# Stores of a bilinear interaction split into even and odd rows on two issuing queues

## The chip, the cores and the metric

The kernel runs on all 8 cores of one Trainium2 chip. Every core runs the same program on its own share of the data, and no core talks to another. The metric is the device time in microseconds (us) of the slowest core. The profile is one execution, and where it shows one core it is core 6, the slowest of that execution, unless another is named.

A core has five engines with an instruction stream each: TensorE (PE in the profile; its weight loads are PEld), VectorE (DVE), ScalarE (ACT), GpSimd (POOL) and SyncE (SP). Data moves between the device memory and the core's on-chip memory through 16 DMA engines. A transfer is issued by an instruction on one of the engines' streams and goes into that engine's DMA queue; SPq is SyncE as an issuer of transfers.

## The reference

For each of 2048 rows there are 32 fields of 64 numbers. For each pair of fields (i, j) with i < j there is a 64 x 64 matrix. The output is the product of field i with the pair's matrix, multiplied element by element by field j:

```python
i_idx, j_idx = jnp.triu_indices(32, k=1)          # 496 pairs
v_i = feature_emb[:, i_idx, :]
v_j = feature_emb[:, j_idx, :]
proj = jnp.einsum('bpd,pde->bpe', v_i, bilinear_W)
return proj * v_j                                  # 2048 x 496 x 64, float32
```

## The kernel before

A core takes a quarter of the rows (512, four tiles of 128) and half of the 64 output columns of all 496 pairs. It reads 8.19 MB and writes 32.51 MB. The pairs are cut into 8 chunks of equal width, 62 pairs or 1984 columns each. A **step** is one chunk for one tile: 32 steps, s = 0 to 31, chunk by chunk (c = s // 4) and tile by tile (t = s % 4). Each step fills one stage, a buffer of 128 rows by 1984 float32 numbers, and each stage is stored by one transfer of 992 KB (1.016 MB). There are 16 stage buffers (`STAGES`), used in turn.

In a step, TensorE multiplies (line 203) into three PSUM slots, one unit of work after another, and VectorE multiplies each unit by field j into the stage (lines 243 and 252) and counts it in `unit_done`; a step has three units. The weights of TensorE's products are the transposed fields. They come for two steps at a time: TensorE transposes into `turn_bank` (line 187, "turn p"), and ScalarE copies that into one of five `xT` buffers (line 169, "copy p"), p = 0 to 15. Copy p holds what steps 2p and 2p+1 need. Turn p is issued two steps early, inside step 2p-2, after that step's first unit, and it waits until copy p-2 is done.

SyncE issues all transfers. First come the loads: two small weight loads (line 129), four tiles of x (line 125) and one large load of the remaining weights, 2976 KB (line 135, `rest_loaded`). Then come the 32 stores in order (line 145). Before store s it waits for two things: that store s-2 has landed (`IN_FLIGHT` is 2, semaphore `stored`, line 143), so that at most two stores are under way, and that step s is computed (line 144). After the last store it waits for the last two to land (line 149):

```python
if s >= IN_FLIGHT:
    f = s - IN_FLIGHT
    sp.wait_ge(stored[f % STAGES], 16 * (f // STAGES + 1))
sp.wait_ge(unit_done, UNITS * (s + 1))
sp.dma_start(out_v[c, t, :, :], stage[:, s % STAGES, :]).then_inc(stored[s % STAGES], 16)
```

ScalarE does nothing but the 16 copies. VectorE waits before step s, from step 16 on, until the store that used its stage buffer has landed (line 235).

Of the kernel before, what the change touches and what calls it, by code (L numbers as in the profile page):

```python
# [10 lines left out]
def bilinear_interaction_kernel(  # L11
# [23 lines left out]
    TILES = B // ROWS  # L35
    DUOS = F // 2
    CHUNKS = DUOS // 2
    STEPS = CHUNKS * TILES
# [3 lines left out]
    XT_PAIRS = 5  # L42
    STAGES = 16
    IN_FLIGHT = 2
    FIRST_WS = 2
    W_COLS, CHUNK_COLS = w.shape[2], out.shape[2]

# [10 lines left out]
    def place_of(c, field):  # L58

        fields = chunk_fields(c)  # L60
        return sum(pairs_of(f) for f in fields[:fields.index(field)])
# [5 lines left out]
    def unit_of(c, k):  # L67

        low, high = c, DUOS - 1 - c
        if k == 2:  # L70
            spans = [(2 * high + 1 - half, 0, pairs_of(2 * high + 1 - half)) for half in range(2)]
        else:
            spans = []
            for half in range(2):
                n = pairs_of(2 * low + half)
                first = (n + 1) // 2
                spans.append((2 * low + half, 0, first) if k == 0 else (2 * low + half, first, n))
        return [(half, field, p, q) for half, (field, p, q) in enumerate(spans) if q > p]

    UNITS = 3  # L80

    def halves_through(half, s, k):

        return sum(half == h for b in range(s + 1) for j in range(UNITS if b < s else k + 1)
                   for h, _, _, _ in unit_of(b // TILES, j))
# [6 lines left out]
    out_v = out.rearrange("c (t b) n -> c t b n", b=ROWS)  # L92

    with ExitStack() as ctx:
        def sb(name, shape, dt=fp32):
            return ctx.enter_context(nc.sbuf_tensor(name, shape, dt))

        def sem(name):
            return ctx.enter_context(nc.semaphore(name))
# [5 lines left out]
        stage = sb("stage", [ROWS, STAGES, CHUNK_COLS])  # L105
# [8 lines left out]
        x_loaded = [sem(f"x_loaded{t}") for t in range(TILES)]  # L114
        w_loaded = [sem(f"w_loaded{c}") for c in range(FIRST_WS)]
        rest_loaded = sem("rest_loaded")
# [1 line left out]
        xT_ready = sem("xT_ready")  # L118
        products_ready = [sem(f"products_ready{half}") for half in range(2)]
        unit_done = sem("unit_done")  # L120
        stored = [sem(f"stored{r}") for r in range(STAGES)]

        def sync_program(sp):
            def load_x(t):
                sp.dma_start(x_sb[:, t].rearrange("b f d -> b (f d)")[:, 0:X_COLS],  # L125
                             x_v[t, :, 0:X_COLS]).then_inc(x_loaded[t], 16)

            def load_w(c):
                sp.dma_start(w_raw[:, c, :], w[c, :, :]).then_inc(w_loaded[c], 16)  # L129

            for n in range(TILES):
                if n < FIRST_WS:
                    load_w(n)
                load_x(n)
            sp.dma_start(w_raw[:, FIRST_WS:CHUNKS, :],
                         w[FIRST_WS:CHUNKS, :, :].rearrange("c p n -> p c n")).then_inc(rest_loaded, 16)

            for s in range(STEPS):
                c, t = divmod(s, TILES)
                if s >= IN_FLIGHT:  # L140

                    f = s - IN_FLIGHT
                    sp.wait_ge(stored[f % STAGES], 16 * (f // STAGES + 1))
                sp.wait_ge(unit_done, UNITS * (s + 1))
                sp.dma_start(out_v[c, t, :, :], stage[:, s % STAGES, :]).then_inc(stored[s % STAGES], 16)


            for s in range(STEPS - IN_FLIGHT, STEPS):
                sp.wait_ge(stored[s % STAGES], 16 * (s // STAGES + 1))

        def gpsimd_program(pool):

# [3 lines left out]
                                    base=0, pattern=[[-1, ROWS]], channel_multiplier=1).then_inc(ident_ready, 1)  # L156

        def scalar_program(act):

            for p in range(STEPS // 2):  # L160
                act.wait_ge(turned, p + 1)
                if p >= XT_PAIRS:

                    for half in range(2):
                        last = 2 * (p - XT_PAIRS + (1 - half) * TILES // 2) + 1
                        act.wait_ge(products_ready[half], halves_through(half, last, UNITS - 1))
                turn, stacked = turn_bank[p % TURN_BANKS], xT[p % XT_PAIRS]

                nc.scalar.copy(stacked[:, :, :, :], turn[:, :, :, :]).then_inc(xT_ready, 1)  # L169

        def tensor_program(pe):

# [37 lines left out]
            for s in range(STEPS):  # L210
                c, t = divmod(s, TILES)

                pe.wait_ge(xT_ready, s // 2 + 1)
                if t == 0 and c <= FIRST_WS:
                    pe.wait_ge(w_loaded[c] if c < FIRST_WS else rest_loaded, 16)
                for k in range(UNITS):
# [5 lines left out]
        def vector_program(dve):  # L222
            for s in range(STEPS):
                c, t = divmod(s, TILES)
                if c == 0:

                    dve.wait_ge(x_loaded[t], 16)
                if s >= STAGES:

                    dve.wait_ge(stored[s % STAGES], 16 * (s // STAGES))  # L230
                for k in range(UNITS):
                    number = UNITS * s + k
                    pieces = unit_of(c, k)
                    for half, field, p, q in pieces:
                        dve.wait_ge(products_ready[half], halves_through(half, s, k))  # L235
                    if k < 2 and len({q - p for _, _, p, q in pieces}) == 1 and len(pieces) == 2:

                        _, field, p, q = pieces[0]
                        a, b = (place_of(c, f) + u for _, f, u, _ in pieces)
                        n = q - p  # L240
                        window = x_sb[:, t, field + 1 + p:field + 1 + q, 0:E]
                        out_a = stage[:, s % STAGES, a * E:(a + n) * E].rearrange("b (p e) -> b p e", e=E)
                        done = nc.vector.tensor_tensor(  # L243
                            bass.AP(out_a.tensor, out_a.offset, [out_a.ap[0], ((b - a) * E, 2), (E, n), (1, E)]),
                            slot[number % SLOTS][:, :].rearrange("b (m p e) -> b m p e", m=2, e=E)[:, :, 0:n, :],
                            bass.AP(window.tensor, window.offset,
                                    [window.ap[0], ((pieces[1][1] + pieces[1][2] - field - p) * D, 2), (D, n), (1, E)]),
                            ALU.mult)
                    else:
                        for half, field, p, q in pieces:  # L250
                            a = place_of(c, field) + p
                            done = nc.vector.tensor_tensor(  # L252
                                stage[:, s % STAGES, a * E:(a + q - p) * E].rearrange("b (p e) -> b p e", e=E),
                                slot[number % SLOTS][:, half * BANK:half * BANK + (q - p) * E]
                                .rearrange("b (p e) -> b p e", e=E),
                                x_sb[:, t, field + 1 + p:field + 1 + q, 0:E], ALU.mult)
                    done.then_inc(unit_done, 1)

        sync_program(nc.sync)
        gpsimd_program(nc.gpsimd)  # L260
        scalar_program(nc.scalar)
        tensor_program(nc.tensor)
        vector_program(nc.vector)


# [49 lines left out]
```

## Time and profile before

| | |
|---|---|
| time, median of 3 runs | 124.2 us (123.87 to 124.47) |
| the profiled execution's own time | 124.36 us |
| its span on core 6, first to last instruction | 122.7 us |
| spans of the 8 cores | 120.6 to 122.7 us |
| TensorE / VectorE / ScalarE busy on core 6 | 79.4 / 78.3 / 10.6 us |
| moved by the 16 DMA engines | 40.77 MB, mean 332 GB/s |
| stores: issue to landing | 4.6 to 11.3 us, median 5.8 |

The profiled execution's time is 1.66 us more than the span of core 6, which lies before the first and after the last instruction, and 0.16 us more than the median. Times inside the profile count from the start of the span. "DMA share" is the mean busy share of the core's 16 DMA engines; it reads a little over 1 in places. "GB/s" is what they moved in the stretch.

### The profile page before, as it was taken

How to read it: one execution, taken by the hardware profiler on the slowest of the kernel's cores; microseconds unless marked ns; L12 is line 12 of the kernel's file. 1: busy time of each engine (PE TensorE's matmuls, PEld its weight loads, DVE VectorE, ACT ScalarE, POOL GpSimd, SP SyncE). 2: the span in 40 equal slices, each digit the busy share in tenths (PEclk: the TensorE clock that was granted, in tenths of full speed). 3: DMA queues.
4: the chain of work that ended last, by engine and by line, in shares of the span. 5: the costliest groups of instructions: out<-in, count | busy, mean ns of one | idle time of the engine just before them, and what ended most of it. 6: DMA issues, size and time to landing. Idle time of an engine off the chain costs nothing.

```text
span 122.7 us, 1280 instructions; the slowest of 8 cores (120.6 to 122.7 us)
## 1 busy us (share of the span) xinstructions
PE 79.4 (65%) x440; PEld 40.7 (33%) x440; DVE 78.3 (64%) x156; ACT 10.6 (9%) x17; POOL 0.7 (1%) x6
## 2 busy tenths in 40 slices
PE   0001289799998989889899999999998840000000
PEld 0000045344444535445354464554554400000000
DVE  0000016779899898989999999999999990000000
ACT  4000100110110101101011010110110000000000
POOL 2000000000000000000000000000000000000000
PEclk9999999999999999999999999999999998555555
DMA  2989999999999969998899999996969999999995
GB/s 34 311 270 308 342 331 321 338 322 438 383 347 352 318 238 380 398 347 323 334 349 352 362 380 365 347 349 225 401 243 414 370 360 349 349 354 352 344 360 228
DMA packets 6261, 40.77 MB, mean 332 GB/s; under 512 B 624, under 2 KB 624, under 8 KB 6256
## 3 DMA queue, kind: packets, MB, share of 16 engines
q1 hardware_dynamic: 6256, 40.70, 92.2%
q8 instruction: 3, 0.05, 0.2%
q14 instruction: 2, 0.02, 0.1%
HBM read 8.19 MB, written 32.51 MB: 332 GB/s over the span
## 4 chain that ended last, share of the span: by engine, by line
DVE 31%; PE 30%; DMA 10%; issue 9%; SPq 1%; ACT 1%; DVEq 0%
PE slot L203 24%; DVE stage L252 24%; DMA x_sb<-x 10%; DVE stage L243 7%; PE turn_bank L187 5%; ACT xT L169 1%; SPq L129 1%; SPq L125 0%; DVEq L235 0%
## 5 line engine op out<-in xcount | busy, mean ns | idle before, releaser
L203 PE MATMUL slot<-w_raw,xT 64*128 64x448 f32 (+12 forms) x376 | 70.2, 491 | 7.1 <-DVE stage L252 4.0
L252 DVE TENSOR_TENSOR stage<-slot,x_sb 128x448 f32<-128x448 f32 (+12 forms) x124 | 52.9, 484 | 20.2 <-PE slot L203 19.7
L203 PEld LDWEIGHTS slot<-w_raw,xT 64*128 64x128 f32 x376 | 33.9, 191 | 37.0 <-issue 15.3
L243 DVE TENSOR_TENSOR stage<-slot,x_sb 128x960 f32<-128x960 f32 (+7 forms) x32 | 29.4, 919 | 2.8 <-PE slot L203 2.6
L187 PE MATMUL turn_bank<-ident,x_sb 128*128 128x128 f32 x64 | 11.2, 296 | 13.6 <-DMA x_sb<-x 13.6
L169 ACT COPY xT<-turn_bank 128x512 f32<-128x512 f32 x16 | 9.4, 585 | 80.6 <-PE turn_bank L187 80.6
L187 PEld LDWEIGHTS turn_bank<-ident,x_sb 128*128 128x128 f32 x64 | 6.9, 145 | 21.6 <-issue 16.5
L169 ACT ACT_TABLE_LOAD x1 | 1.3, 1283 | 0.7 <-PEq L300 0.7
L155 POOL TENSOR_SCALAR_AFFINE_SELECT ident<-ident 128x128 f32<-128x128 f32 x1 | 0.3, 292 | 0.2 <-POOL ident L153 0.2
L153 POOL MEMSET ident<- 128x128 f32 x1 | 0.2, 204 | 0.3 <-POOLq L300 0.3
L300 POOL MEMSET const-bfloat16-1.0<- 128x1 bf16 x1 | 0.1, 101 | 0.0
L300 POOL MEMSET const-uint8-127<- 128x1 uint8 x1 | 0.1, 101 | 0.0
L300 POOL MEMSET const-float32-0.0<- 128x1 f32 x1 | 0.1, 98 | 0.2 <-issue 0.2
L300 POOL MEMSET const-float32-1.0<- 128x1 f32 x1 | 0.1, 98 | 0.0
## 6 DMA issues: line engine op xcount, KB each, us to landing
out<-stage SPq DMA_DIRECT2D x32, 992.0 KB, 5.8
x_sb<-x SPq DMA_DIRECT2D x4, 1008.0 KB, 13.2
w_raw<-w SPq DMA_DIRECT2D x1, 2976.0 KB, 24.7
w_raw<-w SPq DMA_DIRECT2D x2, 496.0 KB, 7.0
```

The lines of the kernel that those rows point to most:

```text
L129: sp.dma_start(w_raw[:, c, :], w[c, :, :]).then_inc(w_loaded[c], 16)
L153: nc.gpsimd.memset(ident[:, :], 0.0).then_inc(ident_zero, 1)
L155: nc.gpsimd.affine_select(out=ident[:, :], in_=ident[:, :], compare_op=ALU.not_equal, fill=1.0, base=0, pattern=[[-1, ROWS]], channel_mult ...
L169: nc.scalar.copy(stacked[:, :, :, :], turn[:, :, :, :]).then_inc(xT_ready, 1)
L187: done = nc.tensor.transpose(turn_bank[p % TURN_BANKS][:, g, i, :], x_sb[:, t, first:first + 2].rearrange("b m d -> b (m d)"), ident[:, :])
L203: nc.tensor.matmul(slot[number % SLOTS][:, half * BANK:half * BANK + (q - p) * E], stacked[half * D:(half + 1) * D, g, s % 2, :], w_raw[ha ...
L243: done = nc.vector.tensor_tensor(bass.AP(out_a.tensor, out_a.offset, [out_a.ap[0], ((b - a) * E, 2), (E, n), (1, E)]), slot[number % SLOTS ...
L252: done = nc.vector.tensor_tensor(stage[:, s % STAGES, a * E:(a + q - p) * E].rearrange("b (p e) -> b p e", e=E), slot[number % SLOTS][:, h ...
L300: nc = _bacc.Bacc("TRN2", target_bir_lowering=False, num_devices=1)
```

## The change

Each store is cut into two transfers of 496 KB (0.508 MB): the even rows of the stage (64 of 128), issued by SyncE as before, and the odd rows, issued by ScalarE. Each half has its own semaphore, and each of the two queues waits for its own half of step s-2, so each has at most two halves under way. ScalarE's stores stand between its copies: after copy p, for p from 4 on (`COPIES_AHEAD`), come the odd rows of steps 2p-8 and 2p-7; the last eight steps follow copy 15. Before its first store ScalarE waits for the large weight load.

```diff
-        stored = [sem(f"stored{r}") for r in range(STAGES)]
+        stored = [[sem(f"stored{r}_{h}") for h in range(2)] for r in range(STAGES)]
...
-                    sp.wait_ge(stored[f % STAGES], 16 * (f // STAGES + 1))
+                    sp.wait_ge(stored[f % STAGES][0], 16 * (f // STAGES + 1))
                 sp.wait_ge(unit_done, UNITS * (s + 1))
-                sp.dma_start(out_v[c, t, :, :], stage[:, s % STAGES, :]).then_inc(stored[s % STAGES], 16)
+                sp.dma_start(out_v[c, t, 0::2, :], stage[0::2, s % STAGES, :]).then_inc(stored[s % STAGES][0], 16)
...
             for s in range(STEPS - IN_FLIGHT, STEPS):
-                sp.wait_ge(stored[s % STAGES], 16 * (s // STAGES + 1))
+                for h in range(2):
+                    sp.wait_ge(stored[s % STAGES][h], 16 * (s // STAGES + 1))
...
+            def store_odd_rows(s):
+                c, t = divmod(s, TILES)
+                if s == 0:
+                    act.wait_ge(rest_loaded, 16)
+                if s >= IN_FLIGHT:
+                    f = s - IN_FLIGHT
+                    act.wait_ge(stored[f % STAGES][1], 16 * (f // STAGES + 1))
+                act.wait_ge(unit_done, UNITS * (s + 1))
+                act.dma_start(out_v[c, t, 1::2, :], stage[1::2, s % STAGES, :]).then_inc(stored[s % STAGES][1], 16)
...
                 nc.scalar.copy(stacked[:, :, :, :], turn[:, :, :, :]).then_inc(xT_ready, 1)
+                if p >= COPIES_AHEAD:
+                    for s in range(2 * (p - COPIES_AHEAD), 2 * (p - COPIES_AHEAD) + 2):
+                        store_odd_rows(s)
+            for s in range(STEPS - 2 * COPIES_AHEAD, STEPS):
+                store_odd_rows(s)
...
-                    dve.wait_ge(stored[s % STAGES], 16 * (s // STAGES))
+                    for h in range(2):
+                        dve.wait_ge(stored[s % STAGES][h], 16 * (s // STAGES))
```

On ScalarE, from the start of its program: the rows with a minus are its whole program before, those with a plus the program after the change up to the stores behind copy 6. `stored0_1` is the semaphore of step 0's odd rows.

```order
-L169 ACT_TABLE_LOAD [waits barrier_Pool_Activation_PE_DVE_SP_release]
-L169 COPY xT<-turn_bank 128x512 [waits turned] x5
-L169 COPY xT<-turn_bank 128x512 [waits products_ready1,products_ready0,turned] x11
+L182 ACT_TABLE_LOAD [waits barrier_Pool_Activation_PE_DVE_SP_release]
+L182 COPY xT<-turn_bank 128x512 [waits turned] x5
+L171 DMA out<-stage 64x1984 [waits unit_done,rest_loaded]
+L171 DMA out<-stage 64x1984 [waits unit_done]
+L182 COPY xT<-turn_bank 128x512 [waits products_ready1,products_ready0,turned]
+L171 DMA out<-stage 64x1984 [waits unit_done,stored0_1]
+L171 DMA out<-stage 64x1984 [waits unit_done,stored1_1]
+L182 COPY xT<-turn_bank 128x512 [waits products_ready1,products_ready0,turned]
+L171 DMA out<-stage 64x1984 [waits unit_done,stored2_1]
```

Before, 16 copies stood in a row with nothing between them; now the first five stand alone, and from then on two stores stand between one copy and the next, each with a wait for an earlier store.

On SyncE, at the change from loads to stores, before:

```order
L135 DMA w_raw<-w 128x6x992
L145 DMA out<-stage 128x1984 [waits unit_done] x2
L145 DMA out<-stage 128x1984 [waits unit_done,stored0]
L145 DMA out<-stage 128x1984 [waits unit_done,stored1]
L145 DMA out<-stage 128x1984 [waits unit_done,stored2]
```

and after the change:

```order
L136 DMA w_raw<-w 128x6x992
L146 DMA out<-stage 64x1984 [waits unit_done] x2
L146 DMA out<-stage 64x1984 [waits unit_done,stored0_0]
L146 DMA out<-stage 64x1984 [waits unit_done,stored1_0]
L146 DMA out<-stage 64x1984 [waits unit_done,stored2_0]
```

The order on SyncE is the same, with 64 rows in a store instead of 128 and the wait on the even half alone.

## Rows read from the trace of the kernel before

**Rows 1.** Cores: span and mean granted TensorE clock, cores 6 and 7

```profile
core 6: 122.7 us, clock 0.921
core 7: 120.6 us, clock 0.929
```

**Rows 2.** DMA queues of core 6: packets, MB, share of 16 engines

```profile
q1 hardware_dynamic: 6256, 40.70, 92.2%
```

**Rows 3.** SyncE's waits: for whom, us in total, times, longest us

```profile
SPq L145 <- DMA out<-stage: 78.1, 30, 4.3
...
SPq L149 <- DMA out<-stage: 4.4, 1, 4.4
```

**Rows 4.** DMA issues: count, KB each, median us from issue to landing

```profile
out<-stage SPq DMA_DIRECT2D x32, 992.0 KB, 5.8
...
w_raw<-w SPq DMA_DIRECT2D x1, 2976.0 KB, 24.7
```

**Rows 5.** SyncE's timeline, several windows: start us, length us, instruction, count

```profile
4.42 0.68 SPq L135 DMA_DIRECT2D w_raw<-w  x1
...
32.05 3.09 SPq L145 DMA_DIRECT2D out<-stage  x2
...
45.59 0.33 SPq L145 DMA_DIRECT2D out<-stage  x1
...
114.95 3.33 SPq L145 DMA_DIRECT2D out<-stage  x2
```

**Rows 6.** Core 6 by stretches: engines' busy us, granted clock, DMA share, GB/s

```profile
2.00:20.00 18.00, 5.68 (x16) 3.01 (x18) 1.77 (x3) 0.60 (x2) 0.00 (x0) 1.00 0.98 296
...
29.00:37.00 8.00, 7.45 (x46) 3.80 (x46) 7.30 (x14) 1.17 (x2) 0.00 (x0) 1.00 1.02 383
37.00:50.00 13.00, 11.75 (x72) 5.75 (x68) 12.16 (x26) 1.17 (x2) 0.00 (x0) 1.00 0.88 326
50.00:65.00 15.00, 13.86 (x84) 7.51 (x84) 14.18 (x31) 1.76 (x3) 0.00 (x0) 1.00 0.93 344
...
80.00:101.00 21.00, 18.25 (x112) 9.45 (x108) 20.91 (x44) 1.76 (x3) 0.00 (x0) 1.00 0.89 337
101.00:118.00 17.00, 0.00 (x0) 0.00 (x0) 0.37 (x1) 0.00 (x0) 0.00 (x0) 0.57 1.01 350
```

**Rows 7.** The same stretches on core 7

```profile
29.00:37.00 8.00, 7.46 (x46) 3.80 (x48) 7.28 (x14) 1.17 (x2) 0.00 (x0) 1.00 1.01 386
37.00:50.00 13.00, 11.73 (x71) 5.72 (x68) 12.18 (x26) 1.17 (x2) 0.00 (x0) 1.00 0.96 353
50.00:65.00 15.00, 13.89 (x84) 7.50 (x84) 14.18 (x31) 1.76 (x3) 0.00 (x0) 1.00 0.94 357
...
80.00:101.00 21.00, 18.22 (x111) 9.44 (x108) 20.91 (x44) 1.76 (x3) 0.00 (x0) 1.00 0.94 361
101.00:118.00 17.00, 0.00 (x0) 0.00 (x0) 0.34 (x1) 0.00 (x0) 0.00 (x0) 0.57 0.99 353
```

**Rows 8.** Core 6 by short stretches, around one pause and at the end

```profile
45.00:46.00 1.00, 1.00 (x5) 0.38 (x6) 1.00 (x3) 0.00 (x0) 0.00 (x0) 1.00 0.14 56
46.00:47.00 1.00, 1.00 (x8) 0.68 (x10) 1.00 (x3) 0.42 (x1) 0.00 (x0) 1.00 0.66 278
47.00:48.00 1.00, 1.00 (x12) 0.59 (x8) 0.64 (x2) 0.17 (x1) 0.00 (x0) 1.00 1.08 444
48.00:49.00 1.00, 0.75 (x6) 0.30 (x4) 1.00 (x4) 0.00 (x0) 0.00 (x0) 1.00 1.03 421
...
120.00:120.50 0.50, 0.00 (x0) 0.00 (x0) 0.00 (x0) 0.00 (x0) 0.00 (x0) 0.50 1.10 460
...
121.50:122.00 0.50, 0.00 (x0) 0.00 (x0) 0.00 (x0) 0.00 (x0) 0.00 (x0) 0.50 0.16 64
```

**Rows 9.** ScalarE's timeline, copy 4 and copy 15: start, length, instruction [idle before]

```profile
36.04 0.58 ACT L169 COPY xT<-turn_bank 128x512 f32<-128x512 f32 x1 [4.77 <-PE turn_bank L187]
...
91.39 0.58 ACT L169 COPY xT<-turn_bank 128x512 f32<-128x512 f32 x1 [4.18 <-PE turn_bank L187]
```

**Rows 10.** VectorE's timeline, its last instructions: start, length

```profile
100.18 1.19 DVE L252 TENSOR_TENSOR stage<-slot,x_sb 128x448 f32<-128x448 f32 x2
```

More of the change, by code:

```diff
@@ L44, in bilinear_interaction_kernel @@
     IN_FLIGHT = 2
+    COPIES_AHEAD = 4
     FIRST_WS = 2
```

## The prediction, made before the changed kernel ran

> **What bounds the kernel now.** The transfers do. I read the DMA queues first: one queue carries everything and its packets keep the 16 engines busy 92.2% of the span [rows 2]. SyncE's waits say the same: of its waits before a store, 30 were for an earlier store, 78.1 us in all [rows 3]. VectorE ends at 100.18 + 1.19 = 101.4 us [rows 10], and the last store, issued at 118.0 (the second of a pair that ends at 114.95 + 3.33 = 118.3, [rows 5]), keeps SyncE waiting 4.4 us more [rows 3], to the end at 122.7. The last 21 us are stores alone. So the end is set by when stores begin to flow, at what rate they flow, and how well the last ones overlap.
>
> They begin late. The large weight load is issued at 4.42 [rows 5] and lands 24.7 us later [rows 4], at 29.1. The first store lands at 32.05, when the third is issued [rows 5], 2.95 us after that load: it had stood behind it in the same queue. From 29.1 on, 32.51 MB have to go out.
>
> The rate has a ceiling that cores 6 and 7 seem to share. Their GB/s summed are 679, 701, 698 and 703 in the stretches 37 to 50, 50 to 65, 80 to 101 and 101 to 118 [rows 6, 7]. In the last one both shares are near 1 with no compute beside them; in the others core 6's engines are busy 0.88 to 0.93 and the sum is the same. And at 120.0 to 120.5, when core 7 is about done (its span is 120.6, [rows 1]), core 6 alone reaches 460 [rows 8]. So a pause on one core is mostly used by its neighbour. I use 350 GB/s a core: 1.45 us for half a store of 0.508 MB, 2.9 for a whole one.
>
> **The change part by part.** *Start.* Even halves start where the stores started. Odd halves don't: ScalarE's first one stands behind copy 4, which ends at 36.04 + 0.58 = 36.6 [rows 9]. In the 7.5 us from 29.1 to 36.6 the kernel before moved 7.5 x 383 GB/s [rows 6] = 2.87 MB. After the change only even halves can go. A queue alone, with two halves under way, has this cycle: last bytes to landing about 0.7 us (the last bytes go by 122.0, [rows 8], and the wait ends at 122.7), landing to first bytes about 0.75 us (a store issued at 45.59, [rows 5]; the stretch 46 to 47 is 0.66 busy, so bytes begin near 46.34, [rows 8]). The gap of 1.45 is just covered by the other half's 1.45 of movement, so the lone queue can do 5 halves in 7.5 us. It cannot do more than that anyway: copy 4 comes from turn 4, inside step 6, and so only steps 0 to 5 exist, the last one barely. Five halves are 2.54 MB; 0.33 MB are missing, 0.95 us at 350. Then ScalarE's first bytes come 0.75 us after 36.6, while SyncE, caught up, gets a half every 2.5 us (copies 4 and 15 lie 55.35 us apart [rows 9], 11 pairs of steps): 0.508 / 2.52 = 202 GB/s, 0.11 MB short, 0.3 us. Together 1.3 us. Some comes back: after a pause both 444 and 421 GB/s are seen [rows 8], and before, the stretch 29 to 37 ran above 350 by 33 x 8 = 0.26 MB, worth 0.75 us, which may now come later. I take half of that: **+0.9 us** (0.5 to 1.3).
>
> *Middle.* Four halves under way are as many bytes as two stores, and a new one is issued after 0.5 MB has landed instead of 1 MB. That covers pauses like the one at 45 to 46, where the share fell to 0.14 [rows 8] because a store lands only with its slowest engine. What filling them is worth is the distance of the two cores' sum from 703: 24 GB/s over 13 us, 2 over 15 and 5 over 21 [rows 6, 7], halved for one core and divided by 350: 0.45 + 0.04 + 0.15 = 0.6 us at most, nothing at least (the neighbour had used them). **-0.3 us**.
>
> *Tail.* I take equal shares for the two queues when both are full, 2.9 us a half each. SyncE leads by its 5 halves, so it has 27 left at 37.4 and is done at 37.4 + 27 x 2.9 = 115.7. ScalarE then has 5 left and goes alone with two under way: 7.25 us if they run at 350. With half of the cover that the stores before had, the pauses weigh more. Their cost with full cover is a share of 0.90 (the mean of 0.88, 0.93 and 0.89 over 13, 15 and 21 us, [rows 6]). Ten per cent of 7.25 is 0.7. The trace has one queue only, so shares are bounded like this: were SyncE's served first, it would take 202 GB/s and be done at 37.4 + 27 x 2.52 = 105.4, with 148 GB/s left for ScalarE, 20 of its halves done and 12 to go alone, and 10% of 17.4 us is 1.7; were ScalarE's served first, it would catch up, with no tail. I take equal shares as the middle: **+0.7 us** (0 to 1.7).
>
> The Trainium skill has a rule that speaks against smaller transfers: "DMA: Bandwidth & Descriptors", section Rules for kernel authors, asks for transfers of at least 1 MiB for full bandwidth, and its section on the anatomy of a DMA puts a fixed 2.0 us on each. The rows make that fixed part 1.45 us here. By the page's figure, an estimate, the lone queue's two halves would take 1.45 + 2.0 = 3.45 us instead of 2.9, and five halves in the tail 1.4 us more, which would put the sum 0.7 us higher.
>
> *Engines.* ScalarE's 32 issues (SyncE's is 0.33 us, [rows 5]) fall into its idle time, 4 us and more before each copy [rows 9]. Its waits do not: copy p now stands behind the odd half of step 2p-9, and that behind the landing of step 2p-11. At 2.9 us a half, step 21's odd half is issued at 36.6 + 20 x 2.9 = 94.6, so copy 15 ends at 95.2 instead of 92.0. A turn comes two steps, 5 us, before its use, so most of these 3.2 us is slack; at worst VectorE ends at 104.6 instead of 101.4. SyncE comes to step 31 at about 115.7 - 5.8 = 110, so this is hidden, at nothing; without that cover each us would count. VectorE's wait for a free stage looks back 16 steps, while the odd halves lag by about 8: nothing. The semaphores of the added transfers cost what the existing ones do, inside these rates.
>
> Sum: 0.9 - 0.3 + 0.7 = +1.3 us. Against the profiled execution, 124.36 + 1.3 = 125.7; that execution lies 0.16 above the median of 124.2, so **125.5 us**. Bounds: -0.1 to +3.0, that is 124.1 to 127.2.
>
> **The rivals.**
>
> *No change.* Two queues feed the same 16 engines; if the ceiling of about 350 a core decides all and the missing 0.33 + 0.11 MB at the start are made up fully at 420 to 440 GB/s, only the issue time moves, which was hidden. For it: the pair's sum in three stretches out of four. Against it: rates above 350 last only a few us in the rows. Time: 124.2 to 124.5. This is also what the Trainium skill says in "DMA: Bandwidth & Descriptors", Issuing engines are not separate DMA queues: issuing from several engines saves only the sequencer's issue time.
>
> *Faster, because the pauses go.* If the shares of 0.88 to 0.93 are lost time and the two cores can move more than 703 together, as they did in 29 to 37 (383 + 386 = 769, [rows 6, 7]), the 64 us from 37 to 101 shrink: at the midpoint of 736 by 64 x (1 - 699 / 736) = 3.2 us, less 1.6 for start and tail: 122.6; at 769, 5.8 - 1.6: 120.0. It decides from about 717 on, where 64 us give back 1.6. Against it: the last stretch has no pause and stays at 703.
>
> *Much slower, because half-row stores move slower.* Each now has every second row of 7.9 KB, four for an engine instead of eight. The slowest long stretch of transfers is the loads' 296 GB/s [rows 6]. From 37.4 on, 59 halves or 30 MB take 85.6 us at 350; at 335 they take 89.5, and the time is 129.4; at 296 it is 141. It decides over the forecast from about 345 down. Nothing in the trace speaks for it but that loads with other row lengths ran slower.
>
> **How the numbers follow.** The forecast, with its range of 124.1 to 127.2, gets 0.52, no change 0.18, faster 0.20, much slower 0.10. A difference under 0.5%, 0.6 us, cannot be told from none here, so the borders are 123.6 and 124.8. A tenth of the forecast's chance lies below 124.8: same 0.18 + 0.05 = 0.23, slower 0.47 + 0.10 = 0.57, faster 0.20. The range of 122.8 to 127.6 leaves out half of the faster case (0.10), half of the much slower one (0.05) and 0.02 of the forecast.
>
> **What would show it.** Start: between 29 and 37 us the changed kernel moves clearly less than 383 GB/s, with ScalarE's first store near 36.6. Middle: the shares rise toward 1 while the two cores' sum stays near 703. Tail: SyncE's last store lands 6 to 8 us before the end, and ScalarE goes on alone. Engines: copy 15 is some 3 us later and VectorE ends by 105. The prediction is wrong if the summed rate in the middle rises above 717, if the odd halves keep up although they start late, or if the lone queue at the end runs with long pauses.

## The result and the profile after

The changed kernel takes **126.56 us** (median of 6 runs, 126.37 to 126.93), the kernel before beside it 124.43. The ratio is **1.0179**, 95% interval 1.0148 to 1.0209: 2.1 us slower. The forecast was 1.3 us, the direction and the range held, the size did not. The slowest core of the profiled execution is now core 4.

The spans of four cores, to be read beside [rows 1]: core 7 rose from 120.6 to 124.1, and the mean of all eight from 121.8 to 124.3. All cores became slower, not one.

```profile
core 4: 125.0 us, clock 0.925
core 5: 122.8 us, clock 0.925
core 6: 124.7 us, clock 0.915
core 7: 124.1 us, clock 0.927
```

The DMA queues of core 4 (packets, MB, share of 16 engines) beside [rows 2], and SyncE's waits beside [rows 3]. SyncE's queue carries 24.45 MB (the loads and the even halves), ScalarE's 16.25. SyncE still waits mostly for stores, but 10 times for VectorE as well (it has caught up with the computation). At the end it waits 13.1 us, 11.7 of them in one piece, until the last halves of both queues have landed.

```profile
q1 hardware_dynamic: 4208, 24.45, 55.7%
q10 hardware_dynamic: 2560, 16.25, 34.4%
```

```profile
SPq L146 <- DMA out<-stage: 59.2, 30, 4.1
...
SPq L150 <- DMA out<-stage: 13.1, 2, 11.7
SPq L145 <- DVE stage L271: 12.4, 10, 3.3
```

Cores 6 and 7 by the stretches of [rows 6, 7] (the last two columns are DMA share and GB/s). In 29 to 37 us they move 298 + 304 GB/s instead of 383 + 386. In 37 to 50 some comes back, 368 + 369 = 737 instead of 326 + 353 = 679. In 50 to 65 and 80 to 101 the sums are 695 and 700 where they were 701 and 698. In 101 to 118, which was full before (0.99 and more), the shares are now 0.81 and 0.88.

```profile
29.00:37.00 8.00, 7.42 (x45) 3.78 (x46) 7.32 (x14) 1.17 (x2) 0.00 (x0) 1.00 0.72 298
37.00:50.00 13.00, 11.78 (x72) 5.77 (x69) 12.13 (x25) 1.17 (x2) 0.00 (x0) 1.00 0.97 368
50.00:65.00 15.00, 13.83 (x84) 7.50 (x84) 14.17 (x31) 1.75 (x3) 0.00 (x0) 1.00 0.94 345
80.00:101.00 21.00, 17.98 (x110) 9.54 (x108) 19.63 (x41) 1.76 (x3) 0.00 (x0) 1.00 0.92 346
101.00:118.00 17.00, 0.77 (x4) 0.00 (x0) 2.07 (x5) 0.00 (x0) 0.00 (x0) 0.58 0.81 313
```

```profile
29.00:37.00 8.00, 7.33 (x44) 3.69 (x43) 7.54 (x15) 1.17 (x2) 0.00 (x0) 1.00 0.73 304
37.00:50.00 13.00, 11.84 (x74) 5.96 (x70) 11.90 (x26) 1.17 (x2) 0.00 (x0) 1.00 0.99 369
50.00:65.00 15.00, 13.77 (x86) 7.35 (x84) 14.18 (x30) 1.76 (x3) 0.00 (x0) 1.00 0.98 350
80.00:101.00 21.00, 18.59 (x112) 9.64 (x110) 20.07 (x43) 1.76 (x3) 0.00 (x0) 1.00 0.98 354
101.00:118.00 17.00, 0.47 (x4) 0.00 (x0) 1.77 (x4) 0.00 (x0) 0.00 (x0) 0.65 0.88 314
```

A queue alone, on core 4. SyncE's timeline at the start, ScalarE's near the end, then short stretches of both times:

```profile
30.88 0.48 SPq L146 DMA_DIRECT2D out<-stage  x1
...
33.88 0.47 SPq L146 DMA_DIRECT2D out<-stage  x1
...
111.30 0.47 SPq L146 DMA_DIRECT2D out<-stage  x1
```

```profile
97.21 0.58 ACT L182 COPY xT<-turn_bank 128x512 f32<-128x512 f32 x1 [5.46 <-DVE stage L262]
...
117.59 0.48 ACTq L171 DMA_DIRECT2D out<-stage  x1
...
120.58 0.48 ACTq L171 DMA_DIRECT2D out<-stage  x1
```

```profile
31.00:32.00 1.00, 1.00 (x10) 0.27 (x6) 0.84 (x1) 0.00 (x0) 0.00 (x0) 1.00 0.04 16
32.00:33.00 1.00, 0.73 (x5) 0.49 (x6) 1.00 (x4) 0.00 (x0) 0.00 (x0) 1.00 1.10 460
33.00:34.00 1.00, 0.73 (x8) 0.43 (x6) 1.00 (x3) 0.00 (x0) 0.00 (x0) 1.00 1.03 429
...
117.00:117.50 0.50, 0.00 (x0) 0.00 (x0) 0.00 (x0) 0.00 (x0) 0.00 (x0) 0.50 0.08 32
...
118.00:118.50 0.50, 0.00 (x0) 0.00 (x0) 0.00 (x0) 0.00 (x0) 0.00 (x0) 0.50 0.00 0
118.50:119.00 0.50, 0.00 (x0) 0.00 (x0) 0.00 (x0) 0.00 (x0) 0.00 (x0) 0.50 0.61 254
119.00:119.50 0.50, 0.00 (x0) 0.00 (x0) 0.00 (x0) 0.00 (x0) 0.00 (x0) 0.50 1.22 508
121.00:121.50 0.50, 0.00 (x0) 0.00 (x0) 0.00 (x0) 0.00 (x0) 0.00 (x0) 0.50 0.05 16
```

After the issue at 30.88 the share stays at 0.04 until about 32; after the one at 117.59 bytes begin between 118.5 and 119. So 1.1 us pass from issue to bytes, not the 0.75 that I had read from [rows 5, 8]. Once they flow, a lone queue moves faster than 350 GB/s (429 to 508 in these rows), until both of its halves are out; then the core is silent until the next one is under way.

The long silence near 117 us is not core 4's alone. Core 6, then core 7, in the same two microseconds:

```profile
116.00:117.00 1.00, 0.00 (x0) 0.00 (x0) 0.00 (x0) 0.00 (x0) 0.00 (x0) 0.50 0.21 87
117.00:118.00 1.00, 0.00 (x0) 0.00 (x0) 0.00 (x0) 0.00 (x0) 0.00 (x0) 0.50 0.06 24
```

```profile
116.00:117.00 1.00, 0.00 (x0) 0.00 (x0) 0.00 (x0) 0.00 (x0) 0.00 (x0) 0.50 0.13 56
117.00:118.00 1.00, 0.00 (x0) 0.00 (x0) 0.00 (x0) 0.00 (x0) 0.00 (x0) 0.50 0.31 127
```

SyncE's last half is issued at 111.30, ScalarE's at 121.8, 10.5 us later. VectorE's last instruction ends at 102.52 + 1.19 = 103.7 us, from this row:

```profile
102.52 1.19 DVE L271 TENSOR_TENSOR stage<-slot,x_sb 128x448 f32<-128x448 f32 x2
```

**Where the time went.** From the stretches of all eight cores, from 2 us on, I add up what a core has moved, on the mean: 38.11 MB by 113 us before, 37.66 after. The 0.45 MB are 1.3 us at 350 GB/s. What is left of 40.70 MB would take 7.4 us before and 8.7 after at that rate; the mean span is 1.4 us longer than that before and 2.6 after. I call this excess the **end**: it grew by 1.2 us. 1.3 + 1.2 is the 2.5 us that the mean span grew; by the way the end is defined the two must add up to it.

### The profile page after: what moved, and what is told of

It is laid out like the page before. It is cut to its first block, busy times and chain, and to the rows that moved or that the text cites. A ratio compares the mean times of both kernels' runs of the same rounds, so it can differ in the third digit from the quotient of the medians.

```text
span 125.0 us, 1360 instructions; the slowest of 8 cores (122.8 to 125.0 us)
## 1 busy us (share of the span) xinstructions
PE 79.9 (64%) x440; PEld 40.9 (33%) x440; DVE 78.7 (63%) x156; ACT 10.6 (9%) x17; POOL 0.7 (1%) x6
## 3 DMA queue, kind: packets, MB, share of 16 engines
q1 hardware_dynamic: 4208, 24.45, 55.7%
q10 hardware_dynamic: 2560, 16.25, 34.4%
## 4 chain that ended last, share of the span: by engine, by line
DMA 48%; PE 19%; DVE 9%; ACT 2%; issue 2%; SPq 1%; ACTq 0%; DVEq 0%
DMA out<-stage 39%; PE slot L221 16%; DMA x_sb<-x 9%; DVE stage L271 6%; PE turn_bank L205 3%; DVE stage L262 3%; ACT xT L182 2%; SPq L130 1%; ACTq L171 0%; SPq L126 0%; DVEq L254 0%; ACTq L179 0%
## 6 DMA issues: line engine op xcount, KB each, us to landing
x_sb<-x SPq DMA_DIRECT2D x4, 1008.0 KB, 13.1
```

## The experiments

Each kernel's time is a ratio to the kernel before, run beside it on the same chip. The other columns are from the profiled execution: mean span of all cores, of the even and the odd cores, MB by 113 us and the end as defined above.

| kernel | ratio [95%] | mean | even / odd | MB | end |
|---|---|---|---|---|---|
| before | 1 | 121.8 | 122.0 / 121.6 | 38.11 | 1.4 |
| changed | 1.018 [1.015, 1.021] | 124.3 | 124.6 / 123.9 | 37.66 | 2.6 |
| changed_again | 1.018 [1.015, 1.022] | 124.2 | 124.7 / 123.7 | 37.75 | 2.7 |
| halves_one_queue | 1.013 [1.010, 1.015] | 122.1 | 124.0 / 120.2 | 38.23 | 2.0 |
| halves_one_queue_again | 1.011 [1.006, 1.016] | 122.6 | 124.3 / 121.0 | 38.05 | 2.0 |
| column_halves | 1.012 [1.006, 1.018] | 123.1 | 123.9 / 122.4 | 37.93 | 2.2 |
| whole_two_queues | 0.998 [0.996, 1.001] | 122.0 | 121.9 / 122.1 | 38.10 | 1.6 |
| first_three_whole | 1.014 [1.009, 1.019] | 122.1 | 123.2 / 121.0 | 38.28 | 2.2 |
| odd_rows_earlier | 1.014 [1.010, 1.018] | 122.5 | 123.6 / 121.4 | 38.12 | 2.1 |
| odd_rows_later | 1.058 [1.056, 1.061] | 128.8 | 128.9 / 128.7 | 36.24 | 3.1 |
| tail_shared | 1.023 [1.019, 1.027] | 123.8 | 124.6 / 122.9 | 37.93 | 2.8 |
| changed_last_four_whole | 1.021 [1.014, 1.028] | 124.0 | 124.3 / 123.8 | 37.66 | 2.3 |
| changed_three_under_way | 1.016 [1.010, 1.023] | 123.3 | 123.6 / 123.0 | 37.81 | 2.1 |
| before_three_under_way | 1.015 [1.010, 1.020] | 122.9 | 123.8 / 122.0 | 38.20 | 2.8 |
| three_whole_then_two | 1.006 [1.002, 1.009] | 121.6 | 122.6 / 120.6 | 38.14 | 1.3 |
| halves_three_under_way | 1.006 [1.003, 1.009] | 122.6 | 123.5 / 121.8 | 37.77 | 1.3 |
| halves_six_under_way | 1.018 [1.015, 1.021] | 123.7 | 124.7 / 122.7 | 38.09 | 3.3 |
| halves_last_four_whole | 1.003 [1.000, 1.005] | 121.5 | 123.1 / 119.9 | 38.16 | 1.3 |
| halves_three_pauses | 1.047 [1.043, 1.052] | 127.8 | 127.8 / 127.7 | 35.95 | 1.2 |
| whole_halves_whole | 1.008 [1.005, 1.011] | 122.0 | 122.6 / 121.4 | 38.11 | 1.6 |

**halves_one_queue** undoes the second queue and keeps the halves.

```diff
+                for h in range(2):
+                    if s >= IN_FLIGHT:
+                        f = s - IN_FLIGHT
+                        sp.wait_ge(stored[f % STAGES][h], 16 * (f // STAGES + 1))
+                    sp.wait_ge(unit_done, UNITS * (s + 1))
+                    sp.dma_start(out_v[c, t, h::2, :], stage[h::2, s % STAGES, :]).then_inc(stored[s % STAGES][h], 16)
...
```

> SyncE issues both halves of each store itself, even rows then odd rows, four halves under way, and ScalarE only copies. The stores are cut as in the changed kernel, but nothing lags. Lag theory (the 2.1 us come from the odd halves starting about 7 us late, which leaves the transfers short of work at the start and one queue alone at the end): 124.4 us, give or take 0.6, no pause over 1 us in the last 10 us. Split theory (64-row halves move slower or pause more, whoever issues them): 126.0 to 126.8.

Measured 125.35 us against 123.77: between the two. The mean span is nearly that of before, so the shortage is gone, but even cores end 3.7 us after odd ones, and the slowest decides. Cores 6 and 7 in 65 to 80 us show it long before the end (core 6, then core 7):

```profile
65.00:80.00 15.00, 14.60 (x86) 7.53 (x88) 14.66 (x31) 1.76 (x3) 0.00 (x0) 1.00 0.87 341
```

```profile
65.00:80.00 15.00, 14.45 (x88) 7.41 (x84) 14.67 (x31) 1.76 (x3) 0.00 (x0) 1.00 1.01 360
```

Their sum is 701, and 711 in the same stretch before. So halves cost something that I had not counted.

**first_three_whole** gives SyncE the first three steps whole.

```diff
+                by = 1 if s < WHOLE else 2    # WHOLE = 3
+                sp.dma_start(out_v[c, t, 0::by, :], stage[0::by, s % STAGES, :]).then_inc(stored[s % STAGES][0], 16)
...
+                    for s in range(WHOLE + 2 * (p - COPIES_AHEAD), WHOLE + 2 * (p - COPIES_AHEAD) + 2):
```

> SyncE stores the first three steps whole, in the time in which ScalarE has not begun, and the halves begin with step 3, so that both queues stand at the same step. Lag theory: both the shortage at 29 to 37 us and the lone tail go, 124.4 us or up to 0.6 less, and the last stores of the two queues are issued within 3 us of each other. Split theory, and the theory that the waits on ScalarE which hold up its copies are the cost: 126.0 to 126.8, since the halves and the waits are still there from step 3 on.

The shortage is gone (38.28 MB by 113 us) and so is most of the growth of the mean span, but the time is 1.4% over that of before, as even cores are now 2.2 us late. The lag theory was right for the mean and not for the slowest core.

**tail_shared** hands the odd halves of the last two steps to SyncE.

```diff
+            for n, s in enumerate(range(STEPS - HANDED, STEPS)):    # HANDED = 2
+                f, h = (STEPS - IN_FLIGHT + n, 0) if n < IN_FLIGHT else (s - IN_FLIGHT, 1)
+                sp.wait_ge(stored[f % STAGES][h], 16 * (f // STAGES + 1))
...
+            for s in range(STEPS - 2 * COPIES_AHEAD, STEPS - HANDED):
```

> As the changed kernel, but SyncE, once through with its even halves, also takes the odd halves of the last two steps, so that ScalarE ends with step 29. Only the tail changes. If the tail carries most of the loss (core 4 moved 62% of the time from 116 us on, about 3 us idle): 124.6 to 125.3 us. If the start carries it and the tail only its forecast 0.7 us: 125.9 to 126.2. Split theory: 126.5.

1.023: no gain, and neither figure for the tail came; the split theory's 126.5 is the nearest. The lone queue's pauses are gone (355 GB/s on the mean of the cores from 117 to 118 us, 119 in the changed kernel), but the end is still 2.8 us: four halves are under way near the end again, as long as both queues store.

**odd_rows_later** doubles the suspected cost.

```diff
-    COPIES_AHEAD = 4
+    COPIES_AHEAD = 6
```

> The odd halves begin after copy 6 instead of copy 4, some 10.5 us later; nothing else changes. Lag theory: in these 10 us SyncE alone gets a half per 2.5 us, 202 GB/s against 350, 1.5 MB or 4.3 us, of which two thirds come back as after the first shortage (0.66 MB missing at 29 to 37 us, 0.44 MB above the old rate at 37 to 50), and the lone tail is 3 or 4 halves longer at 1.8 us instead of 1.45: 1.4 + 1.2 us more, 129.2 us (128 to 131). Split theory: 126.5, as the halves are the same. Theory of the held-up copies: no slower than 126.5, as copies are held less when the stores stand further behind them.

131.0 us, at the upper end of the lag theory's range; the others are out. By 113 us 1.4 MB more are missing.

**odd_rows_earlier** takes the lag away, and the copies are held all the more.

```diff
-    COPIES_AHEAD = 4
+    COPIES_AHEAD = 2
```

> The changed kernel with the odd halves after copy 2 instead of copy 4, so that they begin when the large weight load is in, at about 29 us. Lag theory: no shortage at 29 to 37 us, no lone tail, the mean span of the cores 1.5 to 2 us less than that of the changed kernel, as with first_three_whole; the slowest core 0.3 to 0.8 us less (1.2 to 1.5% over the kernel before), since the uneven cores stay. Theory of the held-up copies: ScalarE now holds every copy until a step four back is stored, TensorE and VectorE end near 112 us instead of 104, and if that is what costs, it is slower than the changed kernel by 1 us or more.

As the lag theory had it: 38.12 MB by 113 us, mean span 1.7 us less than in changed_again beside it, 1.014. VectorE ends at 108.06 + 1.19 = 109.3 us and this costs nothing that shows, which rules the held-up copies out as the cost. The row is VectorE's last on core 2:

```profile
108.06 1.19 DVE L271 TENSOR_TENSOR stage<-slot,x_sb 128x448 f32<-128x448 f32 x2
```

**changed_again** is the changed kernel beside odd_rows_earlier, with no edit.

> The changed kernel once more, to stand beside the other three of this group on the same chip. All theories: 1.8% over the kernel before, give or take 0.4.

1.018 again.

**column_halves** is halves_one_queue with the stores cut by columns.

```diff
-                    sp.dma_start(out_v[c, t, h::2, :], stage[h::2, s % STAGES, :]).then_inc(stored[s % STAGES][h], 16)
+                    a, b = h * CHUNK_COLS // 2, (h + 1) * CHUNK_COLS // 2
+                    sp.dma_start(out_v[c, t, :, a:b], stage[:, s % STAGES, a:b]).then_inc(stored[s % STAGES][h], 16)
```

> As halves_one_queue (SyncE issues both halves, four under way), but a half is all 128 rows by half of the columns instead of every second row. In halves_one_queue the even cores kept their transfers busy 87 to 91% of the middle and ended 3.7 us after the odd ones on average (123.95 against 120.25), with the mean of all cores at 122.1. Row theory (64 rows, every second one, are what some cores carry badly): even and odd cores end within 1.2 us of each other and the time is within 0.5 us of the kernel before. Count theory (twice as many transfers of half the size do it, however cut): even cores again 3 us later, and 1.2 to 1.6 us over the kernel before.

1.012: it is not the even and odd rows. The count theory fits the time, but only half of its 3 us between even and odd cores came: 1.5 us.

**whole_two_queues** keeps whole stores and alternates the queue.

```diff
+            for s in [0, 1] + list(range(2, STEPS, 2)):    # SyncE
...
+                if p >= 4:                                  # ScalarE, after copy p
+                    store_step(2 * p - 5)
```

> Whole stores of 128 rows, two under way as before, but from step 3 on the odd steps are issued by ScalarE and the even ones by SyncE: two queues without halves and without a lag of more than 2 us at the start. If the second queue or the waits between ScalarE's copies cost something by themselves: 1 us or more over the kernel before. If only the cut into halves and the lag do: within 0.5 us of it, even and odd cores within 1.2 us of each other.

0.998 [0.996, 1.001]: a second queue costs and brings nothing. This agrees with the rule of the Trainium skill that I cited for "no change" ("DMA: Bandwidth & Descriptors", Issuing engines are not separate DMA queues).

**changed_three_under_way** and **before_three_under_way** are one edit in either kernel.

```diff
-    IN_FLIGHT = 2
+    IN_FLIGHT = 3
```

> The changed kernel with three halves under way in each queue instead of two. The late start stays (SyncE alone cannot store steps that are not computed), the lone queue in the tail has half as much cover again. Lag theory with a tail of 1.2 us: the pauses after 113 us go and the time is 0.8 to 1.5 us less than that of the changed kernel, 1.0 to 1.4 us over the kernel before. If the tail costs nothing and all of the 2.1 us are the start and the uneven cores: 1.8 to 2.3 us over the kernel before.

> The kernel before with three whole stores under way instead of two. Ceiling theory (two neighbouring cores share about 703 GB/s and one's pause is the other's gain): shares near 1 in the middle, the summed rate of two cores unchanged within 1%, time within 0.5 us of the kernel before. Pause theory (the shares of 0.88 to 0.93 are lost time): 2 to 4 us less.

The first, 1.016, does not tell the theories apart. The second was expected the same and is 1.5% slower. It has 3 MB under way, shares near 1 on all cores in the middle, and is not behind at 113 us, yet its end is 2.8 us. On core 4 the rows from 119 us on show that a few engines drag on for 3 us:

```profile
119.00:120.00 1.00, 0.00 (x0) 0.00 (x0) 0.00 (x0) 0.00 (x0) 0.00 (x0) 0.50 0.83 325
120.00:121.00 1.00, 0.00 (x0) 0.00 (x0) 0.00 (x0) 0.00 (x0) 0.00 (x0) 0.50 0.29 119
121.00:122.00 1.00, 0.00 (x0) 0.00 (x0) 0.00 (x0) 0.00 (x0) 0.00 (x0) 0.50 0.15 56
122.00:123.00 1.00, 0.00 (x0) 0.00 (x0) 0.00 (x0) 0.00 (x0) 0.00 (x0) 0.50 0.08 32
```

**three_whole_then_two** has two under way again from step 26 on, **halves_last_four_whole** the last four steps whole; **halves_one_queue_again** is the latter's base.

```diff
-                    f = s - IN_FLIGHT
+                    f = s - (IN_FLIGHT if s < STEPS - 6 else 2)    # IN_FLIGHT = 3
```

```diff
+                by = 2 if s < STEPS - 4 else 1
+                for h in range(by):
...
```

> The kernel before with three whole stores under way up to step 25 and two from step 26 on. End theory (with three under way the slowest engine has more left when the last store is issued): most of the 1.5% goes, within 0.5% of the kernel before. Middle theory: 1.2 to 1.6% over it, as with three throughout.

> As halves_one_queue, but the last four steps are stored whole, two under way. End theory (what halves cost is that the last few engines end late): 0.7 to 1.3 us less than halves_one_queue and even cores within 1.5 us of odd ones. Middle theory (the even cores are behind all along, 335 to 346 GB/s against 360 from 50 us on): no less than 0.4 us of a change, even cores still 3 us later.

> halves_one_queue once more, to stand beside the other three of this group on the same chip: 1.25% over the kernel before, give or take 0.4, even cores 3 us later than odd ones.

1.006 and 1.003 against 1.015 and 1.011: the end theory holds in both, the end falls to 1.3 us. The same stretches on core 4 of three_whole_then_two stop at once:

```profile
120.00:121.00 1.00, 0.00 (x0) 0.00 (x0) 0.00 (x0) 0.00 (x0) 0.00 (x0) 0.50 0.98 373
121.00:122.00 1.00, 0.00 (x0) 0.00 (x0) 0.00 (x0) 0.00 (x0) 0.00 (x0) 0.50 0.67 278
122.00:123.00 1.00, 0.00 (x0) 0.00 (x0) 0.00 (x0) 0.00 (x0) 0.00 (x0) 0.50 0.00 0
```

Even cores stay 2 to 3 us behind odd ones in both, against the end theory, so the unevenness is another thing than the long end.

**halves_three_under_way** and **halves_six_under_way** vary the depth, **halves_three_pauses** adds pauses.

```diff
+                    f, g = divmod(2 * s + h - HALVES, 2)    # HALVES = 3 or 6
+                    if f >= 0:
+                        sp.wait_ge(stored[f % STAGES][g], 16 * (f // STAGES + 1))
```

```diff
+                if s in (8, 16, 24):
+                    for h in range(2):
+                        sp.wait_ge(stored[(s - 1) % STAGES][h], 16 * ((s - 1) // STAGES + 1))
```

> As halves_one_queue, with three halves (1.5 MB) under way instead of four. So far whole stores on two queues cost nothing (0.998 of the kernel before), but four halves on one queue (1.0125), column halves (1.012) and three whole stores under way (1.015) all cost, with even cores ending 2 to 4 us after odd ones. Pressure theory (fuller queues leave an engine or a core that is behind no pause in which the others wait for it, so the last ones end later): with fewer bytes under way the shares fall, even and odd cores end within 1.2 us of each other, and the time is within 0.5 us of the kernel before. Count theory (halves cost as such): 1.2% over it or more, even cores late as before. Cover theory (1.5 MB are too little): both kinds of cores below 690 GB/s for two neighbours, 2 us or more over.

> As halves_one_queue, with six halves (3 MB) under way instead of four. Pressure theory: shares of 1.0 on all cores in the middle, the last engines end 2 to 3 us after the first ones of their core, and 1.5 to 2.5% over the kernel before, as with three whole stores under way. Count theory: 1.2%, as with four. Cover theory: at or below the kernel before.

> As halves_one_queue, but before steps 8, 16 and 24 SyncE waits until everything under way has landed: three pauses of about 2 us in which nothing moves on that core. Pressure theory (a pause lets what is behind catch up, on the core and beside it): the uneven cores come within 2 us and the time is at or below that of halves_one_queue, although 6 us of pauses are added. If pauses are simply lost: 3 to 6 us slower; if the neighbour only takes them: the same time, and cores as uneven as without.

1.006, 1.018, 1.047. The first lies between the pressure and the count theory, the second in the pressure theory's range. The end grows with the halves under way: 1.3, 2.0 and 3.3 us with three, four and six. With three, the time saved at the end is partly lost before it (37.77 MB). The pauses are simply lost, 4.5 us of time: the pressure theory's claim that a pause pays for itself is wrong, though the cores do come out even.

**changed_last_four_whole** and **whole_halves_whole** put whole stores on SyncE for the last four steps of the changed kernel and of first_three_whole.

```diff
+                by = 2 if s < STEPS - LAST else 1    # LAST = 4
+                sp.dma_start(out_v[c, t, 0::by, :], stage[0::by, s % STAGES, :]).then_inc(stored[s % STAGES][0], 16)
...
+            for s in range(STEPS - 2 * COPIES_AHEAD, STEPS - LAST):
```

> The changed kernel, but SyncE stores the last four steps whole, so that ScalarE ends with step 27. The late start stays, the lone tail goes, and no halves are left at the end. If the changed kernel's 1.8% are a shortage at the start (about 1.3 us net) and an end of its own (about 1 us): 0.8 to 1.2% over the kernel before. If the start is all: 1.6 to 1.9%. If the end is all: within 0.4%.

> first_three_whole with the last four steps stored whole by SyncE as well: two queues with halves in the middle alone. If start and end are all that the change costs: within 0.4% of the kernel before. If halves on two queues cost in the middle too: 0.8% or more over it.

1.021 [1.014, 1.028] and 1.008 [1.005, 1.011]. The first is nearest to the theory that the start is all, but does not show it: two whole stores of SyncE's and two halves of ScalarE's are under way near the end, 3 MB, and the end is still 2.3 us. The second shows what is left of the change without its start and its end: 0.8%, with even cores 1.2 us behind.

## Why the prediction had the direction and not the size

*Start.* Right in kind: ScalarE's first odd half was issued at 35.5 us on core 4 (forecast near 36.6; the issue does not wait for the copy to end), and 29 to 37 us ran at 306 GB/s instead of 385 on the mean of the eight cores. That is 0.63 MB or 1.8 us missing, where I had 1.3. Most of it, 1.5 us, is lost between 30 and 33 us, where the three means are 314, 65 and 304 GB/s, and 435, 416 and 368 before. **The step that failed is "the gap of 1.45 is just covered by the other half's 1.45 of movement".** From 31 to 32 us both halves have run dry on all eight cores (16 to 151 GB/s each), so the gap, 1.8 us as it turned out (below), is not covered, and no neighbour is there to use it.

More came back than I had: 365 GB/s instead of 338 from 37 to 50 us, 0.34 MB or 1.0 us, against 0.4 for the start and 0.3 for the middle, which this stretch cannot tell apart. So the net of 0.8 us from 29 to 50 lies near the forecast 0.6 because two misses cancel, which is luck. The whole deficit at 113 us is 1.3 us here and 1.0, 1.3 and 0.5 in three more traces with the same start (changed_again, changed_last_four_whole, tail_shared); 0.3 of the 1.3 arise before 29 us, so the figure for a single trace is rough. That the late halves are the cause is shown by odd_rows_earlier and first_three_whole, which remove the deficit, and by odd_rows_later, which makes it four times as large (1.87 MB by 113 us).

*Middle.* From 50 to 101 us the sums of two cores are 695 to 710, as forecast, so filled pauses brought little. From 37 to 50 they are 717 to 737, at and above the 717 that I had named as a sign of being wrong, but I read this as the work held back at the start, since halves without a lag make 697 to 701 there (halves_one_queue). Over 37 to 101 as a whole they are 703 to 708, against 697 to 699 before. The rival that is faster is out; before_three_under_way fills every pause and is slower.

*Tail.* **+0.7 us forecast, +1.2 measured** as the growth of the end. I had spread pauses of 10% over the time in which ScalarE is alone. That part is cheaper: from 118 to 123 us the mean of the eight cores is 334 GB/s, 0.2 us lost. On core 4 two halves take 2.99 us (117.59 to 120.58), close to my 2.9, though not as I had it: a half alone moves in about 1.2 us (0.508 MB at the 429 GB/s above), and the gap is 1.8 (0.7 from the last bytes to landing, [rows 1, 8], and 1.1 from issue to bytes). The other half covers 1.2 of it, and some 0.6 us are silent in each cycle. What I had left out is the handover. When SyncE's queue falls empty, ScalarE's two halves run dry with it, again on all cores within 3 us. From 114 to 118 us the means are 313, 257, 131 and 119 GB/s, which is 1.7 us lost. This is the lone queue with long pauses that the prediction names as a sign of being wrong. With 0.7 us after 123 it makes the end of 2.6; before, all of the 1.4 lie in the last 4 us.

The Trainium skill's fixed 2.0 us ("DMA: Bandwidth & Descriptors", Anatomy of one DMA), which that section gives for transfers issued by GpSimd, gave an estimate of 3.45 us for the two halves and 126.2 for the sum. The cycle of 2.99 us is nearer to the rows' figure, the gap of 1.8 us nearer to the Trainium skill's.

*What the forecast put at nothing.* Four halves counted as the same as two whole stores. Without any lag, halves cost 1.2% (halves_one_queue, column_halves), and the end is 2.0 to 2.2 us instead of 1.4. With the last four steps whole again, the end is 1.3 and the time 1.1 us less (halves_last_four_whole), so most of this cost is at the end. What remains of it, 0.3% [0.0, 0.5], is hardly clear of none, though even cores end 3.2 us after odd ones there. In the changed kernel the lag and the halves do not add up, as removing the lag alone brings only 0.4% in the slowest core and 1.7 us in the mean.

*Engines.* Copy 15 ended at 97.8 us (forecast 95.2), VectorE at 103.7 (at most 104.6), both hidden as forecast.

**What stays open.** Why even cores fall behind when more or smaller transfers are under way, at an unchanged sum, was not found; the pauses evened them out, at a price. How the 1.2 us at the end divide between the lone queue and the halves is not settled either. By difference some 0.5 us come with the lag, as the end is 2.6 and 2.7 us with it and 2.1 and 2.2 without (odd_rows_earlier, first_three_whole). But tail_shared and changed_last_four_whole took the lone queue away and were not faster; they have four transfers under way near the end where the changed kernel has two, so they do not separate the two causes. No version here beats the kernel before beyond its interval.

## What to carry to other kernels

When stores are the bound, a second issuing queue brought nothing by itself here (0.998), and a queue that starts late can pay twice: while the other cannot fill the engines alone, and again when the other falls empty. Do not count a gap as covered by the second transfer under way if both can run dry at the same time, and look whether the neighbouring cores pause in the same microsecond. Add up the bytes moved up to a fixed time and look at the last three microseconds separately; the average rate hides both. More transfers under way filled pauses here, but as two cores' sum did not rise, they only lengthened the end; try fewer for the last stores.

## What the runs showed that I had not expected

A third whole store under way raised the shares in the middle to 1.0 and cost 1.5%, and more than half of that came back by reducing the depth for the last six steps alone. From 50 to 101 us two neighbouring cores kept a sum of 683 to 727 GB/s in every run but those with added pauses and with three halves under way, but not in equal parts: 341 and 360 with halves on one queue. After a common pause both move faster for a short time (from 33 to 34 us in the changed kernel all eight cores move 397 to 444 GB/s each), and so a deficit can come back in part.
